# Row loads issued four tiles ahead of the expert loop instead of six, in a layer of linear attention and mixture of experts

## The chip, the cores and the metric

The kernel runs on one core of one Trainium2 chip, as one program. The time is that of the device for one execution, in microseconds (us); three executions of the kernel before were timed, and one of them was profiled. The core has TensorE (PE, with its weight loads as PEld), VectorE (DVE), ScalarE (ACT), GpSimd (POOL) and SyncE (SP), which here does nothing but issue DMAs.

## The reference

The input is x of 2 x 2048 tokens by 512. The first half is linear attention with 16 heads and 4 key-value heads, with a layer norm ahead of it and one behind it, added to x. The second half, which the change touches, is a mixture of 32 experts, 8 for each token, F = 192:

```python
logits = x @ wg.T
weights, idx = jax.lax.top_k(jax.nn.softmax(logits, axis=-1), K)
weights = weights / jnp.sum(weights, axis=-1, keepdims=True)
# rows sorted by expert: xs, group_sizes
g = jax.lax.ragged_dot(xs, w1, group_sizes)
u = jax.lax.ragged_dot(xs, v1, group_sizes)
h = jax.nn.silu(g) * u
ys = jax.lax.ragged_dot(h, w2, group_sizes)
out = jnp.zeros((T, x.shape[1]), x.dtype).at[t_s].add(ys * w_s[:, None])
```

Its result goes through a layer norm and is added to x again.

## The kernel before

The attention half runs tile by tile of 128 tokens and writes, for each token and each of its 8 experts, one row of 548 floats into `sorted_dram`, in pages of 256 rows that belong to one expert. When it is done, DVE builds two tables from the counts: `table`, with an entry for each expert (its first tile, its number of tiles n), and `at_tile`, with an entry for each tile of 128 rows (its expert and its place). This input makes 276 tiles; experts have between 1 and more than 20 of them, since the load is uneven.

The expert stage runs the 276 tiles in order, with each engine in a loop of its own, and semaphores between them:

- SP, in `moe_sp`, loads. `load_rows` (L341) brings one tile's rows, 274 KB, into a ring of RSLOTS = 4 slots. It waits until tile g-4 has been transposed (s_T, L344), until its tail columns were copied (s_wr, L346), and, by s_ld (L348), until all loads before the pair of g have landed: an even load waits for every load before it, an odd one does not wait for its partner. `load_weights` (L326) brings one expert's weights in four transfers into one of two raw buffers, 1.2 MB. `load_x2` (L352) loads rows for the last stage of the kernel. `fill_pads` (L337) writes padding rows behind an expert's last page.
- For each expert e, SP's `body` (L386) fills the pads of expert e+AHEAD+2, waits until DVE has finished the low pieces of expert e+1 (s_elo, L394), issues the weight loads of expert e+3, then an x2 load for some experts, and then, for each of the expert's n tiles, the row load of the tile AHEAD further on (L402). AHEAD row loads are issued before the loop (L380), and the last ones read tiles behind the end, which the table holds as zeros.
- PE, in `moe_pe`, does for tile g, in this order: transposes the rows of tile g+1 (`rows_t`, L451, matmuls at L456), the up projection of g (L467 to L469), the transposes of the activations of g-1 (L477), the down projection of g-2 (L484 to L488). `rows_t` waits for whole pairs of row loads, 4p+1 or 4p+3 included (L453).
- ACT and DVE, in `moe_act` and `moe_dve`, split values into a high and a low part. Beside the tiles of expert e they convert the weights of expert e+2, piece by piece: ACT the high parts (L523), DVE the low parts (L611, L618). Behind the last piece DVE copies a mark (`all_low`, L623), which raises s_elo.
- POOL, in `moe_pool`, adds each tile's output into `acc_dram` with an indirect DMA (L1487).

AHEAD also sets the width of `at_tile` (AT, L163), the number of pads filled ahead of the stage (L373), and the last wait of the stage for row loads (L405).

Of the kernel before, what the change touches and what calls it, by code (L numbers as in the profile page):

```python
# [38 lines left out]
MAX_TILES = PAGES + 2  # L39
RING = 4  # L40
FSTEPS = TOKENS // PAIR
AHEAD = 6
FRING = 8
XRING = 14
FOUT = 4
# [3 lines left out]
def layer(nc, x_in, wkv_in, bq_in, bkv_in, wq_in, wo_in, wg_in, w13_in, w2_in, out):  # L49
# [9 lines left out]
    with ctx:  # L59
        def sb(name, shape, dt=f32):  # L60
            return ctx.enter_context(nc.sbuf_tensor(name, shape, dt))
# [9 lines left out]
        def stand(eng):  # L71


            eng.sem_inc(s_stood, 1)
# [87 lines left out]
        pos = sb("pos", [P, 2, TOP_K], u32)  # L162
        AT, ES = MAX_TILES + 2 + AHEAD, 4 * EXPERTS  # L163
        tn = bq[:, 0:ES].rearrange("p (i n) -> p i n", i=4)
# [171 lines left out]
        def moe_sp(sp):  # L336
            def fill_pads(e, done):  # L337
                row = sp.value_load(table[0:1, 2, bass.ds(e, 1)], min_val=0, max_val=PAGES * PAGE)
                sp.dma_start(sorted_dram[bass.ds(row, P), :], padrow[:, 0, :]).then_inc(done, 16)

            def load_rows(g):  # L341

                row = sp.value_load(at_tile[0:1, 2, bass.ds(g + 2, 1)], min_val=0, max_val=PAGES * PAGE)
                sp.wait_ge(s_T, g + 1)  # L344
                stand(sp)
                sp.wait_ge(s_wr, g + 1)  # L346
                stand(sp)
                wait(sp, s_ld, g // 2 * 32 if isinstance(g, int) else (g >> 1) * 32)  # L348
                stand(sp)
                sp.dma_start(BIG[:, at(XR, g & (RSLOTS - 1), ROW, ROW)], sorted_dram[bass.ds(row, P), :]).then_inc(s_ld, 16)  # L350
# [21 lines left out]
            sp.wait_ge(s_tabd, 1)  # L372
            for e in range(AHEAD + 2):  # L373
                fill_pads(e, s_fill0)
            for i in range(2):
                sp.wait_ge(s_sc[i], TILES // 2 * TOP_K * 16)
            sp.wait_ge(s_fillx, 16)
            sp.wait_ge(s_fill0, 16 * (AHEAD + 2))
            sp.wait_ge(s_tiles, 1)
            for g in range(AHEAD):  # L380
                load_rows(g)
# [4 lines left out]
            def body(e, q, first, n, m, lo):  # L386
                i = q % 2
                if not isinstance(e, int) or e + AHEAD < EXPERTS:
                    sp.wait_ge(s_fill[i], (e - i) * 8 + 16)
                    stand(sp)  # L390
                if not isinstance(e, int) or e + AHEAD + 2 < EXPERTS:
                    fill_pads(e + AHEAD + 2, s_fill[i])
# [1230 lines left out]
```

## Time and profile before

| | us |
|---|---|
| median of three runs | 2487.98 |
| lowest and highest | 2480.73, 2496.1 |
| the profiled execution | 2480.73 |
| its span in the trace | 2479.0 |

| engine | busy us of the span | share |
|---|---|---|
| PE | 2241.8 | 90% |
| PEld | 1922.5 | 78% |
| DVE | 1575.7 | 64% |
| ACT | 1311.7 | 53% |
| POOL | 956.4 | 39% |

The mean granted clock of TensorE over the span was 0.959 of full speed. The expert stage lasts from about 1205 to 2420 us of the span. In the timelines below each line has the start, the time to the end of the last of the merged instructions, the engine, the source line, the operation, what it writes and reads, and how many were merged; in brackets stands the idle time of the engine before it, and what ended that. `SPq` is SP's sequencer. The transposes of one tile are one line of four L456 matmuls, and the mark of DVE is one L623 copy.

### The profile page before, as it was taken

What the parts mean: (1) busy time and instruction counts of PE and PEld (TensorE: products, weight loads), DVE (VectorE), ACT (ScalarE), POOL (GpSimd) and SP (SyncE); (2) the same over time, 40 slices, a digit from 0 to 9 for tenths busy, and PEclk for the clock granted to TensorE, in tenths of its full rate; (3) what the DMA queues carried; (4) which work ended last, traced back from release to release, by engine and by line L of the source; (5) the groups of instructions that cost most, each with busy time, mean ns of one, the idle gap of its engine ahead of it and who ended that gap; (6) DMA issues with size and microseconds to landing.
All of it is one profiled execution on the core that took longest, in us unless ns stands there. A gap on an engine that the chain in (4) does not pass through costs nothing.

```text
span 2479.0 us, 70739 instructions
## 1 busy us (share of the span) xinstructions
PE 2241.8 (90%) x11850; PEld 1922.5 (78%) x11851; DVE 1575.7 (64%) x4987; ACT 1311.7 (53%) x2794; POOL 956.4 (39%) x1132
## 2 busy tenths in 40 slices
PE   7999899999989999993599979989999899999980
PEld 5887488888858888883488878878889788988970
DVE  4555467777767777773566656666666666666446
ACT  3344456666656656562355545555555555555433
POOL 1212015555535555556133423323343243433432
PEclk9999999999999999996799989999999999999995
DMA  3234103323433233333788778787777778777778
GB/s 120 85 121 124 60 26 107 130 103 119 137 118 131 106 118 120 115 122 132 232 168 184 150 187 169 169 247 170 157 159 145 187 172 183 142 182 145 140 127 292
DMA packets 165858, 359.80 MB, mean 145 GB/s; under 512 B 21280, under 2 KB 21280, under 8 KB 165664
## 3 DMA queue, kind: packets, MB, share of 16 engines
q1 hardware_dynamic: 105280, 214.34, 28.1%
q0 software_dynamic: 60512, 144.74, 28.0%
q8 instruction: 22, 0.36, 0.1%
q14 instruction: 44, 0.36, 0.0%
HBM read 179.34 MB, written 179.66 MB: 145 GB/s over the span
## 4 chain that ended last, share of the span: by engine, by line
PE 30%; issue 8%; DVEq 5%; DMA 4%; SPq 3%; DVE 2%; ACT 1%; POOL 1%; ACTq 0%; POOLq 0%
PE bank L467 5%; PE bank L469 5%; PE bank L468 5%; PE bank L456 3%; DMA BIG<-sorted_rows 3%; PE bank L484 2%; PE bank L488 2%; PE bank L477 2%; PE bank L486 2%; PE bank L485 2%; PE bank L487 2%; DVEq L746 1%; SPq L331 1%; ACT BIG L601 1%; DVEq L791 1%
## 5 line engine op out<-in xcount | busy, mean ns | idle before, releaser
L1487 POOL DMA_INDIRECT moe_sum<-Y,aidx x276 | 434.0, 1572 | 799.0 <-issue 390.5
L967 PE MATMUL bank<-WB,XH 128*128 128x512 f32 x1536 | 476.8, 392 | 0.0
L467 PE MATMUL bank<-WB,XL 128*128 x1104 | 401.1, 363 | 12.9 <-DVE wg L623 9.6
L469 PE MATMUL bank<-WB,XH 128*128 x1104 | 375.7, 340 | 0.0
L468 PE MATMUL bank<-WB,XH 128*128 x1104 | 374.4, 339 | 0.0
L967 PEld LDWEIGHTS bank<-WB,XH 128*128 128x128 f32 x1536 | 290.2, 189 | 58.1 <-issue 0.5
L967 PE MATMUL bank<-WB,XL 128*128 128x512 f32 x768 | 315.4, 411 | 10.2 <-DVE XL L1274 10.2
L967 PE MATMUL bank<-WB,SH 128*128 128x512 f32 x1024 | 317.3, 391 | 0.0
L1553 POOL DMA_INDIRECT sorted_rows<-BIG,pos x256 | 264.3, 1032 | 96.8 <-issue 96.8
L746 DVE SCALAR_TENSOR_TENSOR BIG<-BIG,bank x276 | 95.8, 347 | 285.7 <-issue 166.9
L548 ACT ACTIVATE Y<-bank x278 | 166.5, 599 | 188.9 <-PE bank L488 163.5
L1237 ACT ACTIVATE BIG<-BIG,rec 128x128 f32<-128x128 f32 x512 | 163.6, 391 | 176.5 <-DVE rec L1346 166.6
L537 ACT ACTIVATE BIG<-bank x276 | 91.6, 332 | 301.0 <-PE bank L469 260.0
L467 PEld LDWEIGHTS bank<-WB,XL 128*128 128x128 f32 x1104 | 211.6, 192 | 22.6 <-issue 21.6
L967 PEld LDWEIGHTS bank<-WB,SH 128*128 128x128 f32 x1024 | 192.7, 188 | 37.5
L967 PE MATMUL bank<-WB,SL 128*128 128x512 f32 x512 | 211.1, 412 | 2.8 <-DVE WB L1336 2.8
L468 PEld LDWEIGHTS bank<-WB,XH 128*128 128x128 f32 x1104 | 212.1, 192 | 0.0
L469 PEld LDWEIGHTS bank<-WB,XH 128*128 128x128 f32 x1104 | 210.6, 191 | 0.0
L1495 POOL TENSOR_SCALAR ve<-mv 128x1 f32<-128x1 f32 x128 | 46.9, 367 | 422.1 <-DVE mv L1265 300.0
L738 DVE TENSOR_TENSOR XL<-bank,XH x276 | 190.7, 691 | 15.5 <-ACT XH L532 1.5
L456 PEld LDWEIGHTS bank<-ident,BIG 128*128 128x128 f32 x1108 | 139.7, 144 | 61.5 <-DMA BIG<-sorted_rows 15.8
L456 PE MATMUL bank<-ident,BIG 128*128 128x128 f32 x1108 | 171.9, 279 | 16.4 <-DMA BIG<-sorted_rows 13.7
(225 smaller groups left out, 4469.0 us busy)
## 6 DMA issues: line engine op xcount, KB each, us to landing
BIG<-sorted_rows SPq DMA_DIRECT2D x282, 274.0 KB
Y<-x_in SPq DMA_DIRECT2D x64, 256.0 KB, 2.8
RAW<-w_in SPq DMA_DIRECT2D x16, 768.0 KB
LATE<-w_in SPq DMA_DIRECT2D x16, 768.0 KB
sorted_rows<-BIG SPq DMA_DIRECT2D x33, 274.0 KB, 4.2
moe_sum<-LATE SPq DMA_DIRECT2D x34, 256.0 KB, 3.0
LATE<-x_in SPq DMA_DIRECT2D x32, 256.0 KB
RAW<-wo_in SPq DMA_DIRECT2D x16, 512.0 KB, 3.3
```

The source lines that it names most:

```text
L456: last = nc.tensor.transpose(et[s][:, k * P:(k + 1) * P], xr[:, i, k * P:(k + 1) * P], ident[:, :])
L467: nc.tensor.matmul(eu[s][:, 0:UP], XL[:, s, k, :], wh, start=k == 0, stop=False)
L468: nc.tensor.matmul(eu[s][:, 0:UP], XH[:, s, k, :], wh, start=False, stop=False)
L469: last = nc.tensor.matmul(eu[s][:, 0:UP], XH[:, s, k, :], wl, start=False, stop=k == KC - 1)
L537: nc.scalar.activation(BIG[:, at(SG, parity, FFN, FFN)], PS[:, at(EU, parity, HID, FFN)], ACT.Silu).then_inc(s_sg, 1)
L548: nc.scalar.activation(YF[:, bass.ds(((g + YSLOTS) & (YSLOTS - 1)) * HID, HID)], PS[:, at(ED, parity, HID, HID)], ACT.Copy).then_inc(s_y, 1)
L738: nc.vector.tensor_tensor(XLF[:, at(0, parity, HID, HID)], PS[:, at(ET, parity, HID, HID)], XHF[:, at(0, parity, HID, HID)].bitcast(f32), ...
L746: nc.vector.scalar_tensor_tensor(BIG[:, at(HX, parity, 2 * P, P)], BIG[:, at(SG, parity, FFN, P)], w, PS[:, at(EU + FFN, parity, HID, P)], ...
L967: last = nc.tensor.matmul(ps, w, m, start=start and i == 0, stop=stop and i == len(terms) - 1)
L1237: last = nc.scalar.activation(sqn[:, c % 2, h * P:(h + 1) * P], e[:, c % 2, h * P:(h + 1) * P], ACT.Copy, scale=rec[:, c % 2, h:h + 1])
L1487: nc.gpsimd.indirect_dma_start(acc_dram[:, :], bass.IndirectOffsetOnAxis(aidx[:, s:s + 1], 0), rows, None, compute_op=ALU.add).then_inc(s_ ...
L1553: nc.gpsimd.indirect_dma_start(sorted_dram[:, :], bass.IndirectOffsetOnAxis(pos[:, s, k:k + 1], 0), srow[:, s, :], None).then_inc(s_sc[s], 16)
```

## The change

One constant is lower: row loads run four tiles ahead of the expert loop of SP, pads are filled six experts ahead instead of eight, four row loads instead of six are issued before the loop, and the table of tiles is two entries shorter. The ring keeps its four slots, and every wait keeps its form.

```diff
--- before.py
+++ after.py
@@ -39,7 +39,7 @@
 MAX_TILES = PAGES + 2
 RING = 4
 FSTEPS = TOKENS // PAIR
-AHEAD = 6
+AHEAD = 4
 FRING = 8
 XRING = 14
 FOUT = 4
```

## Rows read from the trace of the kernel before

**Rows 1.** Busy time of each engine in twelve windows, the sum over 1205 to 2420 us.
```profile
sum 1215.00, PE 1135.59 PEld 1019.22 DVE 735.82 ACT 650.67 POOL 433.99; mean PE 94.63 PEld 84.93 DVE 61.32 ACT 54.22 POOL 36.17
```

**Rows 2.** Waits of PE, 1205 to 2420 us: total, times, longest.
```profile
PE bank L456 <- DMA BIG<-sorted_rows: 13.7, 6, 5.7
PE bank L498 <- DMA BIG<-sorted_rows: 7.6, 1, 7.6
```

**Rows 3.** Groups of ACT, 1205 to 2420 us: busy, mean ns, idle before by releaser.
```profile
L523 ACT ACTIVATE WB<-LATE x135 | 85.3, 632 | 18.9 <-DMA LATE<-w_in 18.9
L523 ACT ACTIVATE WB<-RAW x107 | 67.6, 632 | 14.0 <-DMA RAW<-w_in 14.0
```

**Rows 4.** Timeline of PE, 1500 to 1516 us, transposes of tiles 67, 68 and 70.
```profile
1501.69 0.60 PE L456 MATMUL bank<-ident,BIG 128*128 128x128 f32 x4
...
1505.62 0.60 PE L456 MATMUL bank<-ident,BIG 128*128 128x128 f32 x4
...
1515.12 0.60 PE L456 MATMUL bank<-ident,BIG 128*128 128x128 f32 x4
```

**Rows 5.** Timeline of SP, four stretches between 1204 and 2050 us.
```profile
1204.79 10.70 SPq L350 DMA_DIRECT2D BIG<-sorted_rows  x6
...
1223.34 16.44 SPq L350 DMA_DIRECT2D BIG<-sorted_rows  x6
...
1507.12 2.24 SPq L331 DMA_DIRECT2D RAW<-w_in  x4
...
1512.59 44.92 SPq L350 DMA_DIRECT2D BIG<-sorted_rows  x13
...
1515.50 5.71 SPq L350 DMA_DIRECT2D BIG<-sorted_rows  x2
...
1561.41 2.23 SPq L331 DMA_DIRECT2D LATE<-w_in  x4
...
1566.17 0.35 SPq L350 DMA_DIRECT2D BIG<-sorted_rows  x1
...
2039.54 2.18 SPq L331 DMA_DIRECT2D LATE<-w_in  x4
...
2049.65 0.27 SPq L350 DMA_DIRECT2D BIG<-sorted_rows  x1
```

**Rows 6.** Waits of SP, 1205 to 2420 us: total, times, longest.
```profile
SPq L74 <- DMA BIG<-sorted_rows: 117.8, 66, 4.9
SPq L74 <- DVE wg L623: 5.8, 3, 3.0
```

**Rows 7.** Timeline of DVE, the marks before the experts with f=66, 79 and 189.
```profile
1506.02 0.15 DVE L623 COPY wg<-mhalf 128x1 f32 x1
...
1558.81 0.14 DVE L623 COPY wg<-mhalf 128x1 f32 x1
...
2037.47 0.15 DVE L623 COPY wg<-mhalf 128x1 f32 x1
```

**Rows 8.** Timeline of PE, 1557 to 1576 us, transposes of tiles 82 and 84.
```profile
1563.45 0.61 PE L456 MATMUL bank<-ident,BIG 128*128 128x128 f32 x4
...
1572.62 0.66 PE L456 MATMUL bank<-ident,BIG 128*128 128x128 f32 x4 [0.74 <-DMA BIG<-sorted_rows]
```

**Rows 9.** Timeline of PE, 2036 to 2047 us, transposes of tile 192.
```profile
2041.97 0.63 PE L456 MATMUL bank<-ident,BIG 128*128 128x128 f32 x4
```

**Rows 10.** Timeline of ACT, 1953 to 1965 us.
```profile
1961.51 0.63 ACT L523 ACTIVATE WB<-RAW  x1 [6.62 <-DMA RAW<-w_in]
```

**Rows 11.** Timeline of PE, 1439 to 1457 us, transposes of two tiles in sequence.
```profile
1449.58 1.12 PE L456 MATMUL bank<-ident,BIG 128*128 128x128 f32 x4 [5.74 <-DMA BIG<-sorted_rows]
...
1455.12 0.60 PE L456 MATMUL bank<-ident,BIG 128*128 128x128 f32 x4
```

**Rows 12.** Windows: time, busy time (instructions) of each engine, PEclk, DMA share, GB/s.
```profile
1446.00:1454.00 8.00, 4.42 (x19) 4.34 (x20) 2.39 (x4) 1.82 (x4) 3.10 (x2) 0.57 0.72 173
```

**Rows 13.** The page's DMA issues: count, KB of each, us from issue to landing.
```profile
Y<-x_in SPq DMA_DIRECT2D x64, 256.0 KB, 2.8
```

## The prediction, made before the changed kernel ran

> **What bounds the kernel now.** I read the windows first: in the expert stage, 1205 to 2420 us, PE is busy 1135.6 of 1215 us [rows 1], and no other engine comes near it. A stall of PE there is time lost unless something else was about to hold it anyway. Then the waits, for what reaches PE: loads of rows held its matmuls 13.7 us in six places, plus 7.6 us for the very first load [rows 2]. ACT waited 32.9 us (18.9 and 14.0) for weights [rows 3]. So both kinds of transfer that SP issues are already nearly late. Undisturbed, a tile takes PE 3.9 us (1501.69 to 1505.62); at a change of expert one or two tiles take longer [rows 4].
>
> The change touches the order on SP, so its timeline comes next [rows 5]. Each expert shows four weight transfers (L331), for 14 experts an x2 load (L353), and then row loads (L350), which are numbered by adding up the counts: 6 ahead of the loop, 6 for the first expert, and so on. Ahead of the weights of 1561.41 the nine row-load lines (6, 6, 23, 1, 19, 2, 4, 11, 13; two first and last stand there) add up to 85, loads 0 to 84; the loop runs AHEAD = 6 ahead, so the expert's first tile is 79. Call that tile f at every change of expert. There are 29 changes with weight loads, 17 with odd f and 12 with even f.
>
> **What moves.** The ring has four slots, and load g waits until tile g-4 is transposed (L344). So AHEAD does not set how far rows are loaded ahead: that is four in either kernel. It sets where a new expert's weight loads stand among the row loads. Before, loads f+4 and f+5 leave ahead of them; after, both stand behind. The weights wait until DVE has marked the low pieces of the expert before as done (L394, L623). Before, SP comes to this wait so late that it found it unmet only three times, 5.8 us in all [rows 6]. At f=79 the mark ends at 1558.95 [rows 7] and the weights leave at 1561.41 [rows 5]. After, SP's last stop is load f+3, free some three tiles before the mark, so SP will stand at the mark and the weights leave about 0.1 us behind it. Queued on SP behind that wait are the x2 load and row loads f+4 and f+5, which had left before it until now, and PE waits for those.
>
> **When the moved loads land, odd f.** At f=79, before, the first row load behind the weights, 85, was issued 4.8 us after the first weight transfer (1561.41, 1566.17): 2.2 us of weight issues, then x2 and the entry of the loop [rows 5]. It ended PE's wait at 1572.62 [rows 8], so it had landed by 11.2 us behind the weights; its packets' records end 0.5 us sooner. After, the load in this place is f+4 = 83: 1559.05 + 10.7 = 1569.8. PE asks for pairs (L453 waits for 64p + 32 or 64): before transposing tile 82 it needs 82 and 83, and it got there at 1563.45 [rows 8]. Stall 6.3 us. Without an x2 load, at f=189: mark 2037.62 [rows 7], weights 2039.54, the load behind them landed by 2049.65, where the next even one leaves [rows 5]: 10.1 us, by its packets 9.3. PE asks at 2041.97 [rows 9]. Stall 2037.7 + 9.3 - 2042.0 = 5.0 us.
>
> **Even f.** Both moved loads are one pair, asked for a tile later. At f=66: mark 1506.17 [rows 7], weights 1507.12; behind them load 72 at 1512.59, and 73 and 74 from 1515.50 on, 5.71 us together, so that 74, which waits for both of its forerunners, left at about 1520.9 [rows 5]; by the packets the pair landed 13.1 us behind the weights. After: 1506.27 + 13.1 = 1519.4, and PE reached tile 70 at 1515.12 [rows 4]. Stall 4.3 us.
>
> The same subtraction at all 29 changes (mark + 0.1 + the landing behind that expert's own weights, less PE's transposes of tile f+3 or f+4) gives 95 us for the 17 odd ones (2.0 to 8.3, mean 5.6) and 29 us for ten of the even ones, nothing at f=0 and f=170: 124 us. Among experts of one or two tiles one late load is counted twice, or the first stall has already put off the second question: 3.5, 1.8, 2.2, 1.3 and 4.1 us off, 13 in all. Left: +111 us.
>
> **The other terms.** (a) The old stalls for rows were loads f+5 to f+7 behind late weights; the new stalls stand in their places: -14. (b) The weights leave earlier, by SP's lag behind the mark, on average 2.8 us over the 29 (0.1 to 10.7). ACT waited for weights eight times, once 6.62 us where SP had been 4 us late [rows 10]. Between 0 and 32.9 us can go; most of these waits are no longer than the lag, and not all held PE: -20. (c) While PE stands no scatter-adds are made, and the queues carry less: loads behind weights without x2 landed in 6.7 to 8.2 us in four places where PE had just stood, in 9.0 to 11.3 elsewhere. Between 0 and 40 us: -14. (d) The clock: after PE's 5.74 us gap the next tile took 5.5 us (1449.58 to 1455.12) instead of 3.9 [rows 11], and the granted clock was 0.57 in those 8 us [rows 12], mostly the lower level, 1.2 GHz. 1.6 us for each of some 15 new long gaps, less 5 that go: +16. The Trainium skill, TensorE: Matmul & The Clock Gate, section Why this matters for your kernels, says that idle gaps between bursts drop the array to half rate; the trace agrees (5.74 us idle, then 0.57). (e) Two row loads fewer at the end and two pad fills fewer ahead of the stage cost nothing: the end waits for the last scatter-adds (L409), and the pad fills lie beside DVE's table work; without that cover they are about 1 us each.
>
> Sum: 111 - 14 - 20 - 14 + 16 = +79 us. The profiled execution took 2480.7 us (its span 2479.0 and 1.7 around it), the lowest of three; the median is 7.3 higher. 2480.7 + 79 = 2559.7, and half of the 7.3 on top: **2563 us**, 3% slower.
>
> **Rivals.** *The row loads are not held by the weights ahead of them.* Nearest row: a load of 256 KB from x_in lands 2.8 us after its issue [rows 13]. The load at odd f then lands 0.1 + 4.8 + 2.8 = 7.7 us behind the mark; PE asks 4.5 behind it on average: 3.2 x 17 = 54; the even ones 8 more; less 5 counted twice, less 14 and 20, and too short for the clock: +23, 2507 us. Against it: 6.4 us from issue to PE's start at f=79 [rows 5, 8]. The Trainium skill, DMA: Bandwidth & Descriptors, section Anatomy of one DMA, has a fixed 2.0 us plus the bytes at 436 GB/s, by estimate 2.6 us for 274 KB, and the sum would be this rival's; the trace shows such times only where the queue is empty. Chance 0.08.
>
> *The weights decide* (faster). ACT's waits go, half of them on PE's path, and the 13.7 us of PE with five clock drops of 1.6: 16 + 14 + 8 = -38, 2443 us. It decides only if the moved loads land before PE asks, 4.1 to 6.2 us behind the mark at odd f; their issue alone comes 4.8 behind it. Chance 0.03.
>
> *Nothing moves*, because SP still comes late to the weights, held by the even loads' wait for landings (117.8 us in 66 waits [rows 6]): 2480 to 2490. But load f+3 has three tiles of room. Chance 0.03.
>
> *The stalls compound.* Nothing is shared between neighbours (124), the queues are as full as before, every gap drops the clock (25 x 1.6 = 40), and only the 14 comes off: +150, 2631 us. For it: short experts stand in chains, two with f=49 and f=51. Chance 0.14.
>
> **Numbers.** The forecast has 0.72, its own range 2518 to 2605. With the lower half of the compounding case the range is 2512 to 2620. About 1% (25 us) is what a measurement can tell from no change. Faster 0.03; same 0.09, from the first and third rival; slower 0.88.
>
> **What would show it.** Right: PE's waits for row loads grow from 13.7 to between 80 and 120 us, in some 25 places; SP waits for the mark at nearly every expert instead of three times, and the weights leave within 0.2 us of it; ACT waits less for weights; more stretches at the lower clock. Wrong: PE waits for rows below 40 us (first rival), or SP hardly waits for the mark (nothing moves), or the row load behind the weights lands well before 9 us (the size of the stall).

## The result, and the profile after

| | before | after |
|---|---|---|
| median, us | 2488.69 | 2578.57 |
| lowest and highest | 2480.73, 2496.1 | 2574.7, 2585.64 |
| profiled execution, its span | 2480.73, 2479.0 | 2582.25, 2580.5 |

Four executions of each kernel were timed side by side for the medians; the median before is 0.7 us above that of the three known before. The ratio is 1.0365, 95% interval 1.0325 to 1.0405: 3.6% slower. The profiled spans are 101.5 us apart.

The expert stage after, its busy time over 1205 to 2521 us, answers to [rows 1]:

```profile
sum 1316.00, PE 1152.59 PEld 1041.29 DVE 739.34 ACT 651.29 POOL 430.23; mean PE 1152.59 PEld 1041.29 DVE 739.34 ACT 651.29 POOL 430.23
```

The stage is 101.0 us longer (1316 against 1215), so nearly all of the 101.5 us lies in it. PE's busy time grew by 17.0 us for the same 6368 matmuls, and its idle time by the other 84.0. The waits of PE and ACT from 1205 us on say where that idle time is (total, times, longest); they answer to [rows 2] and [rows 3]:

```profile
PE bank L456 <- DMA BIG<-sorted_rows: 117.4, 23, 8.2
PE bank L498 <- DMA BIG<-sorted_rows: 7.5, 1, 7.5
PE bank L477 <- DVE BIG L749: 11.2, 10, 3.2
PE bank L467 <- DVE wg L623: 6.4, 5, 3.3
ACT WB L523 <- DMA LATE<-w_in: 1.3, 1, 1.3
```

PE waits 117.4 us for row loads instead of 13.7 (the very first load, 7.5 us, is as before), and ACT 1.3 us for weights instead of 32.9. What is left of the 84.0 us is 84.0 - (117.4 - 13.7) = -19.7, relief elsewhere. Most of it is at waits for DVE's part of the work, the third and fourth line, 17.6 us together; before they came to 36.2:

```profile
PE bank L477 <- DVE BIG L749: 26.6, 14, 3.4
PE bank L467 <- DVE wg L623: 9.6, 6, 2.8
```

The waits of SP after, against [rows 6]:

```profile
SPq L74 <- DVE wg L623: 139.5, 26, 8.6
SPq L74 <- DMA BIG<-sorted_rows: 97.3, 62, 4.4
```

SP now stands at the mark 26 times instead of three. The change of expert at f=79, the same that was worked out ahead, follows in the timelines of DVE, SP and PE; first DVE's mark:

```profile
1590.97 0.15 DVE L623 COPY wg<-mhalf 128x1 f32 x1
```

SP, which had filled the pads 7 us earlier:

```profile
1584.25 0.36 SPq L339 DMA_DIRECT2D sorted_rows<-BIG  x1
1591.37 2.28 SPq L331 DMA_DIRECT2D LATE<-w_in  x4
1594.07 0.93 SPq L353 DMA_DIRECT2D WB<-after_attention  x1
1597.12 0.35 SPq L350 DMA_DIRECT2D BIG<-sorted_rows  x1
```

PE, the transposes of tiles 81, 82 and 83:

```profile
1590.45 0.60 PE L456 MATMUL bank<-ident,BIG 128*128 128x128 f32 x4
1603.13 1.12 PE L456 MATMUL bank<-ident,BIG 128*128 128x128 f32 x4 [7.25 <-DMA BIG<-sorted_rows]
1609.32 0.60 PE L456 MATMUL bank<-ident,BIG 128*128 128x128 f32 x4
```

The weights leave 0.25 us behind the mark (1591.12, 1591.37), load 83 is issued 5.75 us behind the first of them, and PE starts on its pair 11.8 us behind it, after 7.25 us of idling. Before, the same place had no wait: tile 82 was transposed 4.5 us behind the mark [rows 7, 8], 12.0 us now. The next tile then takes 6.2 us (1603.13 to 1609.32), where 3.9 is the undisturbed time [rows 4]. The windows around this place (length, busy time of PE, PEld, DVE, ACT, POOL, then the granted clock, DMA share, GB/s) show why, and two of 2 us inside them show it more sharply:

```profile
1596.00:1604.00 8.00, 0.87 (x5) 0.85 (x5) 1.25 (x5) 0.60 (x1) 2.40 (x2) 0.61 0.88 215
1604.00:1612.00 8.00, 8.00 (x40) 7.61 (x38) 3.44 (x10) 3.37 (x7) 0.20 (x1) 0.75 0.40 105
```

```profile
1600.00:1602.00 2.00, 0.00 (x0) 0.00 (x0) 0.00 (x0) 0.00 (x0) 0.58 (x1) 0.50 0.86 184
1604.00:1606.00 2.00, 2.00 (x9) 2.00 (x8) 1.04 (x3) 1.11 (x2) 0.00 (x0) 0.50 0.54 140
```

The clock falls to its lower level (0.50, 1.2 GHz) while PE stands, and is still there when PE works again.

### The profile page after: what moved, and what is told of

Same layout as the page of the kernel before. It is cut to its first block, busy times and chain, and to the rows that moved or that the text cites. A ratio compares the mean times of both kernels' runs of the same rounds, so it can differ in the third digit from the quotient of the medians.

```text
span 2580.5 us, 70723 instructions
## 1 busy us (share of the span) xinstructions
PE 2261.6 (88%) x11850; PEld 1945.8 (75%) x11851; DVE 1576.6 (61%) x4987; ACT 1312.1 (51%) x2794; POOL 953.3 (37%) x1132
## 4 chain that ended last, share of the span: by engine, by line
PE 22%; issue 11%; DVEq 8%; DMA 5%; SPq 4%; DVE 3%; ACT 1%; POOL 1%; ACTq 0%; POOLq 0%
PE bank L467 4%; DMA BIG<-sorted_rows 4%; PE bank L469 4%; PE bank L468 4%; PE bank L456 3%; DVEq L746 2%; SPq L331 2%; PE bank L484 1%; PE bank L485 1%; PE bank L488 1%; PE bank L486 1%; PE bank L477 1%; PE bank L487 1%; DVEq L736 1%; DVEq L611 1%
## 5 line engine op out<-in xcount | busy, mean ns | idle before, releaser
L467 PE MATMUL bank<-WB,XL 128*128 x1104 | 410.9, 372 | 7.8 <-DVE wg L623 6.4
L469 PE MATMUL bank<-WB,XH 128*128 x1104 | 385.1, 349 | 0.0
L468 PE MATMUL bank<-WB,XH 128*128 x1104 | 383.5, 347 | 0.0
L967 PEld LDWEIGHTS bank<-WB,XH 128*128 128x128 f32 x1536 | 290.5, 189 | 58.0 <-issue 0.5
L456 PE MATMUL bank<-ident,BIG 128*128 128x128 f32 x1108 | 175.8, 283 | 119.3 <-DMA BIG<-sorted_rows 117.4
L456 PEld LDWEIGHTS bank<-ident,BIG 128*128 128x128 f32 x1108 | 141.0, 145 | 165.8 <-DMA BIG<-sorted_rows 128.4
L467 PEld LDWEIGHTS bank<-WB,XL 128*128 128x128 f32 x1104 | 218.3, 198 | 13.9 <-issue 12.8
L532 ACT ACTIVATE XH<-bank x276 | 163.4, 592 | 123.2 <-PE bank L456 123.2
L967 PEld LDWEIGHTS bank<-WB,SH 128*128 128x128 f32 x1024 | 192.6, 188 | 37.6
L468 PEld LDWEIGHTS bank<-WB,XH 128*128 128x128 f32 x1104 | 219.4, 199 | 0.0
L469 PEld LDWEIGHTS bank<-WB,XH 128*128 128x128 f32 x1104 | 217.7, 197 | 0.0
```

Of the source, the lines that this page charges most:

```text
L456: last = nc.tensor.transpose(et[s][:, k * P:(k + 1) * P], xr[:, i, k * P:(k + 1) * P], ident[:, :])
L467: nc.tensor.matmul(eu[s][:, 0:UP], XL[:, s, k, :], wh, start=k == 0, stop=False)
L468: nc.tensor.matmul(eu[s][:, 0:UP], XH[:, s, k, :], wh, start=False, stop=False)
L469: last = nc.tensor.matmul(eu[s][:, 0:UP], XH[:, s, k, :], wl, start=False, stop=k == KC - 1)
L532: nc.scalar.activation(XHF[:, at(0, parity, HID, HID)], PS[:, at(ET, parity, HID, HID)], ACT.Copy).then_inc(s_exh, 1)
L967: last = nc.tensor.matmul(ps, w, m, start=start and i == 0, stop=stop and i == len(terms) - 1)
```

## The experiments

The theory, called the queue theory below: a row load that stands behind the weights on SP's queue lands 10 to 12 us behind DVE's mark, and with four ahead that is a load which PE wants 4 to 9 us behind it. Against it stand: the pads, which moved too; the place on SP alone, or the bytes ahead alone; and, for the size of the loss, what late weights had cost before.

**The pads.** Row loads four ahead, pads as before:

```diff
+PADS = 6
...
-            for e in range(AHEAD + 2):
+            for e in range(PADS + 2):
...
-                    fill_pads(e + AHEAD + 2, s_fill[i])
+                    fill_pads(e + PADS + 2, s_fill[i])
```

> Row loads four ahead as in the changed kernel, but the pads filled eight experts ahead as before. Queue theory: the pad fill is not what is late, 2570 to 2585 us and 110 to 120 us of PE's waits for rows, as in the changed kernel. Rival, that the pad fills' new place on SP counts: back towards 2490 us.

2579.22 us, one execution, and nearly the same waits (L457 here is L456 of the other kernels):

```profile
PE bank L457 <- DMA BIG<-sorted_rows: 118.5, 25, 8.1
```

The pad fills are no visible part of it.

**One step of the two.** `AHEAD = 5`:

> AHEAD = 5, nothing else: one of the two moved row loads (f+5) stands behind the weights, f+4 ahead of them as before. Queue theory: at odd f the load behind the weights is half of a pair that PE asks for only before tile f+5, 12 to 13 us behind the mark, and lands 10 to 11 behind it: no stall. At even f it is half of the pair that PE asks for before tile f+4, 8.5 to 9.7 us behind the mark: stalls of 1 to 2 us at some nine places. PE's waits for rows: 10 to 25 us against 117 with four and 14 with six. ACT's waits for weights nearly gone, as with four. Time 2450 to 2480 us, so below six. Rival, that the stall grows in proportion to how far the loads are moved: waits of about 65 us, 2533 us. Rival, that weights never held PE: 2485 to 2500 us.

2500.77 us, ratio 1.006 (1.0037 to 1.0083). Waits of PE and of ACT:

```profile
PE bank L456 <- DMA BIG<-sorted_rows: 32.1, 11, 6.7
ACT WB L523 <- DMA LATE<-w_in: 13.6, 4, 5.6
ACT WB L523 <- DMA RAW<-w_in: 5.3, 2, 4.1
```

Of the 104 us that PE's waits for rows grow by from six ahead to four, the first step brings 18 and the second 85. The loss is not in proportion to the distance, as the pair rule has it, and the proportional rival falls. But my own numbers missed, in the waits and in the time. Waits for rows were 32.1 us and not 10 to 25; two of them stand in a chain of short experts, where 6.69 and 5.74 us are lost within 16 us:

```profile
1654.38 1.12 PE L456 MATMUL bank<-ident,BIG 128*128 128x128 f32 x4 [6.69 <-DMA BIG<-sorted_rows]
1669.57 1.11 PE L456 MATMUL bank<-ident,BIG 128*128 128x128 f32 x4 [5.74 <-DMA BIG<-sorted_rows]
```

And the time rose by 12 us and did not fall: ACT waits 14 us less for weights, but nothing of that shows in the time. The rival that weights never held PE had 2485 to 2500 us, and was the nearest.

**The place on SP, or the bytes ahead.** The changed kernel, with each of the four weight transfers cut to 16 partitions (the first is shown), so that most of the weights are never loaded and the expert stage computes with stale ones:

```diff
-            for part, src in ((to[:, 0:W13], w13_in[bass.ds(e, 1), :, :]), ...
+            for part, src in ((to[0:16, 0:W13], w13_in[bass.ds(e, 1), 0:16, :]), ...
```

> Changed kernel, but each of the four weight transfers brings only 16 partitions (an eighth of the bytes or less), so the expert stage computes with stale weights; the number of transfers and the place of the loads on SP are the same. Queue theory: half of the stall is the place on SP behind the mark (issue at 4.8 us), the other half the bytes ahead in the queue. Row loads land about 3 us after issue where no x2 load is ahead, 4 to 5 where one is: stalls 2 to 4 us at odd f, 0 to 1 at even f, PE's waits for rows 45 to 75 us, 2510 to 2540 us. Rival, place on SP alone: waits stay near 117 us, 2578 us. Rival, bytes alone: waits below 20 us, 2465 us.

2509.95 us, one execution. Waits of PE:

```profile
PE bank L456 <- DMA BIG<-sorted_rows: 59.3, 26, 5.2
PE bank L477 <- DVE BIG L749: 14.4, 10, 3.2
PE bank L467 <- DVE wg L623: 8.1, 6, 2.7
```

It is both: without the weights' bytes half of the 117.4 us is left. That half holds the load's late issue, the time that a load takes by itself, and the x2 load that still stands ahead of some. Against the kernel before with the same small weights (the last experiment) PE's waits for rows rise from nothing to 59.3 us, where with full weights they rise by 103.7, and the time rises by 55.7 us (one execution of each) where it rises by 89.9. So of what the change itself costs, the place on SP makes somewhat more than half, and the weights' bytes the rest. At f=79 PE waits here

```profile
1568.50 0.66 PE L456 MATMUL bank<-ident,BIG 128*128 128x128 f32 x4 [2.16 <-DMA BIG<-sorted_rows]
```

2.16 us instead of 7.25, and SP's timeline has load 83 as the first of these three:

```profile
1565.88 5.92 SPq L350 DMA_DIRECT2D BIG<-sorted_rows  x3
```

From its issue to PE's start are 2.6 us here, 6.0 us in the changed kernel (1597.12 to 1603.13).

**The x2 load.** In the changed kernel it goes ahead of SP's wait for the mark:

```diff
+                if lo == 0:
+                    load_x2(e, e)
...
                 if not isinstance(e, int) or e + 3 < EXPERTS:
                     sp.wait_ge(s_elo, e + 2)
                     ...
                     load_weights(sp, e + 3, (q + 1) % 2)
-                if lo == 0:
-                    load_x2(e, e)
...
```

> Changed kernel (AHEAD = 4) with the x2 load moved ahead of SP's wait for the mark, so that it leaves while SP would stand there, and is not between the weights and the row loads. Queue theory: at the 14 experts that have an x2 load the row load is issued about 1 us sooner and has 512 KB less ahead of it, so it lands 1 to 2.5 us sooner; PE's waits for rows fall from 117 to 90 to 105 us, 2550 to 2568 us. Rival, that the bytes of the weights alone are ahead of it: 115 us or more, 2575 us.

2553.88 us, ratio 1.0247 (1.0213 to 1.0282), and PE's waits for rows:

```profile
PE bank L456 <- DMA BIG<-sorted_rows: 92.4, 23, 6.9
```

25 us less, as expected: the x2 load counts too when it stands between the weights and the row load. 18.3 of the 25 us lie ahead of 1715 us (58.2 to 39.9), where 12 of the 14 experts with an x2 load are. This run does not separate the time to issue the x2 load from its bytes.

**The pairs.** In the changed kernel row loads go one by one and PE waits for its own tile:

```diff
-                wait(sp, s_ld, g // 2 * 32 if isinstance(g, int) else (g >> 1) * 32)
+                wait(sp, s_ld, g * 16)
...
-                pe.wait_ge(s_ld, 64 * p + (32 + 32 * (i // 2)))
+                pe.wait_ge(s_ld, 64 * p + 16 * (i + 1))
```

> Changed kernel, but row loads are issued one after another (each waits until the one before has landed) and PE waits for its own tile instead of a pair. Pair theory: at odd f the load f+4 is asked for one tile (4.3 us) later, stall about 2 us in place of 6; at even f load f+4 is asked for as before but alone, about 2 us in place of 4. PE's waits for rows 40 to 70 us, few gaps long enough to lower the clock, 2505 to 2530 us. Rival, that pairs are no part of it and the landing alone counts: 117 us and 2578 us stay. Rival, that loads one after another can't keep up: waits above 117 us spread over all tiles.

2531.19 us, ratio 1.0163 (1.0128 to 1.0198). Waits of PE, ACT and SP:

```profile
PE bank L456 <- DMA BIG<-sorted_rows: 50.4, 20, 6.4
ACT WB L523 <- DMA LATE<-w_in: 11.2, 4, 5.3
ACT WB L523 <- DMA RAW<-w_in: 6.1, 2, 5.9
SPq L74 <- DMA BIG<-sorted_rows: 263.9, 194, 5.9
SPq L74 <- DVE wg L623: 9.3, 11, 1.9
```

The waits for rows are more than halved: with the pair rule go 47 us of the 90 between the medians. That is what is won net of what the one-by-one issue costs, for the edit changes both; it overlaps with the parts found above and is not added to them. The time came out 1 us above what I gave. SP, standing at 194 landings, finds the mark unmet 11 times instead of 26, so it comes late to the weights again at more than half of the changes; what that cost is not shown.

**Towards a faster kernel.** `AHEAD = 5` with the x2 load ahead of the wait:

> AHEAD = 5 with the x2 load ahead of SP's wait for the mark. Queue theory: of the 32 us of waits for rows with AHEAD = 5 nearly all stand at experts with an x2 load; they fall to 10 to 20 us, and ACT's waits for weights stay at 10 to 19 us. 2475 to 2488 us, so level with AHEAD = 6 or below it. Rival, that the 0.6% above AHEAD = 6 come from elsewhere: 2500 us stays.

2487.22 us against 2490.83 for the kernel before in the same comparison, ratio 0.9985 (0.9971 to 0.9999). Waits of PE, the second of them for DVE:

```profile
PE bank L456 <- DMA BIG<-sorted_rows: 18.4, 10, 5.4
PE bank L477 <- DVE BIG L749: 23.4, 14, 4.1
```

It is below the kernel before by 0.15%, with an interval that ends just short of none: the best of the kernels here that compute everything, and hardly worth the name. The same with single waits:

> As the run with AHEAD = 5 and the x2 load ahead of the wait, and row loads one after another with PE waiting for its own tile. With the load behind the weights asked for one tile later at even f, the remaining stalls outside of chains of short experts go (waits for rows 5 to 15 us); but SP stands on each landing, so in chains of short experts the weights leave later, as in the run with single waits and AHEAD = 4 (lags of 6 to 7 us behind the mark). Both together: 2470 to 2495 us; below the run with pairs if pairs matter more, above it if SP's standing does.

2527.88 us, ratio 1.0136 (1.0096 to 1.0176), a miss. Waits of PE, ACT and SP:

```profile
PE bank L456 <- DMA BIG<-sorted_rows: 30.9, 13, 6.1
ACT WB L523 <- DMA LATE<-w_in: 38.4, 7, 10.1
ACT WB L523 <- DMA RAW<-w_in: 22.4, 4, 10.6
SPq L74 <- DMA BIG<-sorted_rows: 294.3, 205, 5.3
```

With one more load ahead of the weights, SP's standing at each landing gets it to the weights late more often: it finds the mark unmet only once, and ACT waits 60.8 us for weights in eleven places. Of the 41 us above the run with pairs, 12.5 are waits of PE for rows (30.9 against 18.4), 11.0 its waits for DVE (40.9 against 29.9, L477 and L467 together), and 14.4 its busy time. Single waits paid with four ahead and cost with five.

**What late transfers cost before.** `AHEAD = 6` with the same small weight transfers, so again with stale weights:

> Kernel before (AHEAD = 6) with each weight transfer bringing only 16 partitions; the expert stage computes with stale weights. It measures what transfers cost PE in the kernel before at all. If late weights hold PE as the prediction had it (20 of ACT's 32.9 us of waits, 13.7 us of rows, some clock drops): 2435 to 2455 us. If ACT's waits for weights were hidden beside PE: 2465 us.

2454.26 us, one execution. Its waits, which have none of PE for rows; then the windows of its stage (1201 to 2396 us) and of the stage of the kernel before (1205 to 2422):

```profile
PE bank L477 <- DVE BIG L749: 23.7, 14, 3.4
PE bank L467 <- DVE wg L623: 10.2, 6, 2.8
ACT WB L523 <- DMA LATE<-w_in: 0.3, 1, 0.3
```

```profile
sum 1195.00, PE 1128.38 PEld 1014.67 DVE 735.07 ACT 649.75 POOL 432.87; mean PE 1128.38 PEld 1014.67 DVE 735.07 ACT 649.75 POOL 432.87
```

```profile
sum 1217.00, PE 1135.59 PEld 1019.22 DVE 735.82 ACT 650.67 POOL 433.99; mean PE 1135.59 PEld 1019.22 DVE 735.82 ACT 650.67 POOL 433.99
```

The total fell within my first range, but the parts say the second. Between these windows the stage is 22.0 us shorter; 13.7 of that are the waits for rows, 7.2 PE's busy time, and 1.1 us remains for the 32.9 us that ACT had waited for weights. The ends of the windows are set by eye: from PE's first row transpose to its last it is 23.0 us (1192.7 to 1169.7), which leaves 2.1. PE's waits for DVE at L477 and L467, through which late weights would reach it, fell by 2.3 us (36.2 to 33.9). So the late weights cost PE 1 to 2 us, not 20.

## Why the prediction was right, and where it was not

The forecast was 2563 us in 2512 to 2620, slower with 0.88; it came to 2578.57. The mechanism is the predicted one, and the marks that were named for it are there, but for one bound: SP at the mark 26 times instead of three, PE's waits for rows 117.4 us in 23 places (80 to 120 in some 25 was given), ACT's waits for weights nearly gone, a lower mean clock (0.941, from 0.959). The weights leave 0.25 us behind the mark where 0.1 was assumed and 0.2 given as the bound. As wholes the rivals fall: that the loads are not held by what is ahead of them (12.0 us from mark to PE's start, 7.7 would be needed), that weights decide, that nothing moves, and that stalls compound to 2631 us. One part of the last came true, though: no relief from emptier queues shows.

By terms, in the profiled executions, which differ by 101.5 us where +79 was forecast:

| term | predicted | measured |
|---|---|---|
| new stalls for rows | +111 | +117.4 |
| old stalls that go | -14 | -13.7 |
| less traffic while PE stands | -14 | not seen |
| clock (measured: PE's busy time) | +16 | +17.0 |
| relief (forecast for late weights, found at other waits) | -20 | -19.7 |
| sum | +79 | +101.0 |

- The waits for rows as a whole (the first three rows; a trace does not tell old stalls from new) rose by 103.7 us where 111 - 14 - 14 = 83 were forecast. At f=79, 6.3 us were forecast and 7.25 came. The subtraction (mark plus landing, less the time at which PE asks) carries over from the trace of before, 6% low in the sum.
- **The step that failed in size is (c)**, 14 us off for queues that carry less while PE stands. The 117.4 us are measured with whatever relief there was, and are above the sum without it. At f=79 PE started 11.8 us behind the weights, where it had started 11.2 us behind them before; in the 8 us that hold most of the gap the DMA share was 0.88, so the queues did not empty. The first row load was issued later at f=79 (5.75 us behind the first weight transfer instead of 4.8), but that is this place's own: over the changes that the two timelines of SP separate, the mean is 5.52 us after and 5.35 before with an x2 load, 4.44 and 4.40 without. A later issue is then worth some 0.1 us at a change, by estimate 3 us in all, and does not explain the 20.7 us between 83 and 103.7.
- **Term (b) failed in its cause**, and that its size came out is luck. I had the relief from weights that leave earlier. The run with AHEAD = 6 and small weights shows that ACT's waits for weights cost PE 1 to 2 us. The relief comes from PE's other waits, for DVE (L477 and L467), from 36.2 to 17.6 us. The two runs with small weights show this without late weights in either: from six to four ahead PE's waits for rows rise from nothing to 59.3 us, and those for DVE fall from 33.9 to 22.5. The reading that fits is that DVE and ACT catch up with the conversion of weights while PE stands for a row load; no run tests it by itself. Had I put this term at 0, the sum would have been +99, nearer to 101 by accident.
- Term (d): PE's busy time for the same matmuls is up by 17.0 us. In windows of 2 us, PE worked 76.9 us at the lower level (granted clock below 0.6) where it had been 37.6; half of the difference, by estimate 19.7 us, is what the clock cost, so it covers the 17.0. It is not all that moves the busy time: with single waits that rose by 19.7 us with only 56.3 us at the lower level. The Trainium skill, TensorE: Matmul & The Clock Gate, section Why this matters for your kernels, has idle gaps put the array back to half rate; the trace agrees, with a granted clock of 0.61 in the 8 us that hold the 7.25 us gap.
- Against the sum by the Trainium skill's DMA: Bandwidth & Descriptors, section Anatomy of one DMA (2.0 us plus the bytes at 436 GB/s, an estimate of 2.6 us for a row load, so 2507 us), the measurement decides: 6.0 us passed at f=79 from the issue of load 83 to PE's start, with the weights ahead of it in the queue. With the weights' bytes cut it was 2.6 us, and there the trace agrees with the page, though that section is about DMAs that GpSimd issues and this load is SP's.

## What to carry to other kernels

A constant named for a distance may set an order instead: here the ring fixes how far rows are loaded ahead, and the constant only says which loads stand ahead of a big transfer that waits for a late event. For such a place write down three times from the trace, the event, the landing of the first load behind the big transfer, and when that load is asked for, and count a wait for a pair as asked for when its first half is. And a wait of an engine that does not bound (32.9 us of ACT for weights, 1 to 2 us of PE) is worth nothing until it is shown to reach the one that does.

## What the runs showed of the hardware

At f=79 a row load of 274 KB behind 1.2 MB of weights and 0.5 MB of x2 on the same queue ended PE's wait 6.0 us after its issue, and 2.6 us after it when the weights' bytes were cut. Nearly as long as those 6.0 us is what SP spends before that issue, 5.75 us from the first weight transfer: 2.3 us for four issues, 0.9 for the x2 load, and 2.1 us from there into a loop and to its first issue (1595.00 to 1597.12). With loads one by one PE waited for rows in only 20 places, at 3.9 us for a tile, so one load in flight mostly keeps up; but SP stood 263.9 us at landings, in 194 places, and came late to the weights more often.
